# A graph network's relation walk: group numbers loaded one at a time under an outer product, and gathers signalled one gather later

## The diff under test

In `gather` the signal that the group before has landed moves from ahead of the third gather to ahead of the fourth. In the walk VectorE's body no longer loads eight numbers at a turn's start: the outer product of visit g + 1 is issued at the end of body g, and body g + 1 then begins with the two loads of one value each, the block of g and the group of g + 2, before it waits for the sum of visit g. The first outer product stands ahead of the loop. The other stages' loads and the order of the VectorE operations stay.

```diff
@@ gather
             for k in range(K):
-                if k == K // 2:
+                if k == K - 1:
                     if u:
                         land(i, u - 1)
@@ relation_walk, VectorE
-            here = []
-
             def body(i, u, last=False):
                 g = i * RING + u
-                if not u:
-                    here[:] = groups_of(nc, m, mybir.EngineType.DVE, i, 2 * RING)
-                need(dve, s("added"), g - 1)
-                outer(g, u, here[u])
                 any_before = u or not isinstance(i, int) or i
                 blk = block_of(m, dve, g - 1) if any_before else None
+                if not last:
+                    eg = dve.value_load(m.eg_i[0:1, bass.ds(g + 1, 1)], min_val=0, max_val=EG - 1)
                 need(dve, s("added"), g)
                 if not last:
-                    dots(g + 1, (u + 1) % RING, i + 1 if u < RING - 1 else i + 2, here[u + 1])
+                    dots(g + 1, (u + 1) % RING, i + 1 if u < RING - 1 else i + 2, eg)
                 if any_before:
                     collect(g - 1, (u + 1) % 2, blk)
                 if not last:
                     score(g + 1, (u + 1) % 2)
                     scaled(g + 1, (u + 1) % RING)
+                    outer(g + 1, (u + 1) % RING, eg)
             nc.vector.memset(m.big[:, 0:NB * ACC1], 0.0).then_inc(s("acc"), 1)
-            dots(0, 0, 1, groups_of(nc, m, mybir.EngineType.DVE, 0, 1)[0])
+            first = dve.value_load(m.eg_i[0:1, 0:1], min_val=0, max_val=EG - 1)
+            dots(0, 0, 1, first)
             score(0, 0)
             scaled(0, 0)
+            outer(0, 0, first)
             groups(dve, body, G // RING - 1)
```

## What the kernel has to compute

```python
x = h[src]; y = h[dst]
c = w_comp[etype]
xb = jnp.einsum('ei,bio->ebo', x, weight)
msg = jnp.einsum('eb,ebo->eo', c, xb)
x_hat = x @ A1_w.T + A1_b
y_hat = y @ A2_w.T + A2_b + rel_emb[etype]
a = jnp.tanh(jax.nn.relu(jnp.sum(x_hat * y_hat, axis=-1) / scale))
nei = jax.ops.segment_sum(a[:, None] * msg, dst, num_segments=N)
curr = h[src[last_e]] @ self_loop_weight
h_new = jnp.where((in_deg > 0)[:, None], nei + curr, 0)
```

## Baseline

| | us |
|---|---|
| median of 3 runs | 10178.83 |
| lowest and highest run | 10178.52, 10178.95 |
| profiled execution | 10187.42 |
| its span, first to last instruction | 10185.9 |
| TensorE matmul busy | 7426.0 |
| VectorE busy | 6327.8 |
| GpSimd busy | 4728.1 |

### Its profile

The page is one execution under the profiler, slowest core; times in us unless marked ns, Lnnn a source line. Parts: engine busy times, 40 slices in busy tenths (PEclk is TensorE's granted clock), DMA queues, the critical chain, the costliest instruction groups (busy, mean ns, idle before and its releaser), DMA issues. The chain is left out here.

```text
span 10185.9 us, 183728 instructions
## 1 busy us (share of the span) xinstructions
PE 7426.0 (73%) x30867; PEld 5623.9 (55%) x30868; DVE 6327.8 (62%) x11370; ACT 908.0 (9%) x3742; POOL 4728.1 (46%) x5670
## 2 busy tenths in 40 slices
PE   1899979788887877765666638966663896666388
PEld 1899969666666444421444426744442674444266
DVE  1333355666664677730577776767777676777777
ACT  0222211000001000000000001200000120000012
POOL 0777600555552788830477730047773005777300
PEclk9999999899997999976688869968886987888698
DMA  9444454444442233367477757457775645677564
GB/s 46 111 119 120 119 152 156 117 119 119 116 117 59 90 110 110 110 236 271 134 182 183 186 146 165 139 137 182 183 187 144 167 132 146 180 186 189 143 167 124
DMA packets 1717751, 1476.66 MB, mean 145 GB/s; under 512 B 951333, under 2 KB 1311774, under 8 KB 1717140
## 3 DMA queue, kind: packets, MB, share of 16 engines
q1 hardware_dynamic: 1437876, 949.34, 35.0%
q0 software_dynamic: 163424, 409.43, 16.0%
q10 hardware_dynamic: 116352, 116.73, 3.3%
HBM read 1110.02 MB, written 364.81 MB: 145 GB/s over the span
## 5 line engine op out<-in xcount | busy, mean ns | idle before, releaser
L620 POOL DMA_INDIRECT gx<-table_g,gi x2352 | 2226.4, 947 | 925.9 <-issue 662.7
L859 PE MATMUL ps<-rows,oh 128*128 x5280 | 1784.5, 478 | 1121.2 <-POOLq L597 763.2
L859 PEld LDWEIGHTS ps<-rows,oh 128*128 128x128 f32 x5280 | 1144.7, 234 | 1721.9 <-POOLq L597 987.5
L1196 PE MATMUL ps<-work,oh 128*128 128x273 f32 (+1 forms) x7040 | 1661.6, 405 | 295.7 <-DVE work L1150 260.6
L1196 PEld LDWEIGHTS ps<-work,oh 128*128 128x128 f32 x7040 | 1359.6, 228 | 596.7 <-issue 234.2
L1150 DVE TENSOR_TENSOR work<-rows,xl 128x1024 f32<-128x1024 f32 (+1 forms) x880 | 872.7, 992 | 470.5 <-PE ps L1196 270.6
L1383 PE MATMUL ps<-work,oh 128*128 128x272 f32 x3520 | 973.5, 436 | 245.8 <-issue 232.4
L736 DVE TENSOR_TENSOR work<-gx,ps 128x768 f32<-128x768 f32 x660 | 629.8, 954 | 809.7 <-PE ps L861 743.6
L593 POOL COPY gi<-src_i 128x16 int32 (+1 forms) x250 | 51.2, 205 | 2323.2 <-ACTq L694 1671.7
L620 POOL DMA_INDIRECT gx<-table_r,gi x784 | 742.0, 946 | 611.6 <-DVE work L1324 378.6
L1383 PEld LDWEIGHTS ps<-work,oh 128*128 128x128 f32 x3520 | 727.0, 212 | 413.9 <-issue 255.3
(11 more groups left out here) (291 smaller groups left out, 7834.5 us busy)
## 6 DMA issues: line engine op xcount, KB each, us to landing
oh<-hot_d SPq DMA_DIRECT2D x880, 256.0 KB, 2.7
oh<-hotT_d SPq DMA_DIRECT2D x660, 256.0 KB
big<-dense_d SPq DMA_DIRECT2D x96, 784.0 KB
dense_d<-big SPq DMA_DIRECT2D x588, 98.0 KB
dense_d<-big ACTq DMA_DIRECT2D x588, 98.0 KB, 1.7
hotT_d<-ohT SPq DMA_DIRECT2D x220, 256.0 KB
hot_d<-oh ACTq DMA_DIRECT2D x220, 256.0 KB, 2.0
ohT<-hotT_d SPq DMA_DIRECT2D x220, 256.0 KB, 2.9
```

The lines of the kernel that those rows point to most:

```text
L620: pool.indirect_dma_start(m.gx[:, u, k, 0:w], None, table, bass.IndirectOffsetOnAxis(m.gi[:, odd, u * K + k:u * K + k + 1].bitcast(U32), 0 ...
L859: ins = nc.tensor.matmul(to, turned, rows, start=True, stop=not adds)
L1196: ins = nc.tensor.matmul(sums(u), m.oh[:, u, k, :], rhs(u % 2)[:, k, :], start=(k == 0), stop=(k == K - 1))
```

## Forecast, written ahead of the run

No engine bounded the whole span; VectorE's register-load stall and TensorE's clock falls cost the walk, landing waits the attention stages. Walk -284, attention -140, first layer 0: -424 us, giving 9755 us, range 9715 to 9870.

## Measured

New time over old: 0.9604, so faster.

| | before | after |
|---|---|---|
| median of the runs, us | 10178.89 (4 runs) | 9781.58 (4 runs) |
| lowest and highest run, us | 10178.52, 10201.42 | 9766.78, 9792.56 |
| profiled execution and its span, us | 10187.42, 10185.9 | 9781.80, 9780.3 |

The changed kernel is faster: ratio 0.9604, 95% interval 0.9592 to 0.9617. The forecast was 9755 us with a range from 9715 to 9870.

The account below looks back on a forecast made before the run.

Parts of the forecast that it names:

- The stall and the clock: Walk: VectorE's 189.9 us idle in register loads at turn starts goes, and with it TensorE's half-clock sums behind it.
- the ring's own: Walk: half of the 108 fetch waits, 0.42 us each, come from TensorE's two-visit cycle rather than from clock falls.
- The rival in which the clock still falls once a turn: Walk: TensorE's half-clock sums stay, keeping 109 us of loss; 9864 us, chance 0.08.
- The cover: Walk: both one-value loads hide under the 2.29 us outer product; if not, 0.8 us more per visit, 9861 us, chance 0.08.
- the ring through TensorE: Walk: outer product, sum, queued fetch and dots form a two-visit cycle that sets the pace, 4.9 us per visit.
- the long first block: Walk: where visits and gathers run one to one, GpSimd at 5.1 us a group may set the pace; 8 us added.
- The alternation of steps: Walk: outer products would come 4.6 and 5.1 us apart in turn.
- The signal in the attention stages: g0 to g2: later signal ends the late starts of third gathers, 159 us in all; 140 us gained, ends 0 and 159.
- slots and turn heads: g0 to g2: waits for a slot, next in line, were let eat 19 us of the 159 us gain.
- the half of that rival: g0 to g2: SyncE's release of stored rows sets the pace and half the gain goes; 9825 us, chance 0.12.
- t: First layer's logits: third gathers already on time, so the later signal gains 0 us, ends -2 and +20.
- The slower rival: Held signal delays consumers while GpSimd waits for a slot, each wait growing by 1.25 us; 10458 us, chance 0.03.

Follow-up runs that it names:

- e3: Kernel before, plus four spare TensorE matmuls of 512 columns during the stall at each turn's start; median 10073.82 us.
- e7: Changed kernel with TensorE fetching the walk's destination rows two visits ahead instead of one; median 9712.41 us.
- e4: Kernel before with the walk's eight-load replaced by one-value loads, one ahead of every outer product and one under it; median 9983.08 us.
- e5: Changed kernel with the landing signal behind the fourth gather instead of ahead of it; median 9754.98 us.
- e6: Changed kernel with a group's landing signal given only ahead of the second gather of the group two later; median 9780.52 us.
- e8: Changed kernel run once more, unaltered; median 9762.87 us.
- e1: Changed kernel with the landing signal back ahead of the third gather, so only the walk's part; median 9882.69 us.
- e2: Kernel before with only the landing signal moved ahead of the fourth gather, the walk's loop as before; median 10060.68 us.
- e9: Changed kernel with both the signal behind the fourth gather and the fetch two visits ahead; median 9688.91 us.

## Looking back

### Why the prediction was right

**The stall and the clock** were read rightly, in mechanism and size. The "issue" row of 189.9 us is gone, and the forecast put 109 us on the falls of the clock; e3 gave back 111 us with the stall untouched. (The prediction says that half of the 108 waits are the ring's own, but takes 0.42 us off each; e3's 39.6 us in 107 pieces show the second to be right.) The rival in which the clock still falls once a turn is out: sums take 3.90 us throughout, but for the walk's first.

**The cover** holds. The trace after has 302 and 305 ns for the two loads, and e7's dots start 2.21 us behind the outer product. The price of a lost cover was put at 0.8 us per load; e4 measured 0.66. The Trainium skill, "DMA: Bandwidth & Descriptors", section "Latency and other measured facts", has a floor of about 600 ns for `tensor_load`; no trace here agrees for the load by itself (302 ns), though what an exposed one costs VectorE together with its register operation, 0.66 us, lies near that figure.

**What is late next** was the ring through TensorE, as forecast, and e7 shows it by opening it. Its size was a little off: 4.9 us per visit and 8 us for the long first block made 1081 us, and 1061.5 were measured. Of the 19 us, (4.9 - 4.825) x 219 = 16 are the ring, which takes 19.3 us per turn in the trace after, 4.825 per visit, in all turns but a few. The other 3 are what is left of the 8 us. GpSimd did set the pace in part of the first block, but only in visits 30 to 39: the two turns there take 20.1 and 19.8 us, 1.3 us more together. The first turn takes 3.4 us more, which the prediction did not have: its first sum runs mostly at the lower clock (6.90 us), and the dots of visit 2 wait for the fetch behind it (the 4.0 us in the row of waits). The alternation of steps that the prediction named is seen early in the walk; near its middle it evens out to 4.77 and 4.82.

**The signal in the attention stages**: no third gather is late, none of it came back at the fourth, and 126 us of the 159 were gained instead of 140. The term that was mis-sized is that of slots and turn heads. It was put at 19 us and came to 159 - 126 = 33, most of it at the first gathers of groups (28.4 + 29.0 + 29.7 against 19.6 + 17.2 + 19.2, 31 us more). About half of that, 16 us, are waits that the profile gives to VectorE's read and SyncE's release; some 17 us more lie at first gathers inside a turn, for which it names no releaser. If those are slots too, which the order of the queue suggests and no row shows, slots are next in line as the prediction said; they took a fifth of the gain, not the half of that rival.

**t** was put at nothing, with bounds of -2 and +20, and gave 8.9 us: outside these bounds. The reason given, that third gathers are on time, is right for nearly all: 12 of 196 were late, by 4 us in all. The other 5 us went from first and second gathers, which is the gain that e5 then shows more of in g.

**The slower rival** would have needed consumers that need a group within 2.4 us of a slot's release. No run shows such a ring: even two gathers of delay (e6) leave the kernel at 9780.52 us.

**What the sum left out** is 33.5 us in two stages that the change doesn't touch. 20.5 are the smoothing loop's other pace, which is no effect of the change (e8). The 13.0 in the last step of the relational layer are the earlier fall of the clock (12.9 us more of busy TensorE): that step takes 181 to 183 us in the two profiles of the changed kernel, e1, e5, e6 and e7, 168 to 172 in the kernel before, e2, e3 and e4, and 173.3 in e9, whose walk is the shortest. A shorter walk alone therefore doesn't decide it, and what does is open.

So the 26.6 us between forecast and median are: 19 and 9 better than forecast in the walk and in t, 14 worse in g, 33.5 worse in stages outside the sum, all in the profiled execution, whose span came out 405.6 us shorter instead of 424; and the rest is that the medians stand otherwise to the profiles than before (9781.58 to 9781.80 now, 10178.83 to 10187.42 before). e8's profile, at the loop's faster pace, has a span of 9761.6 us, 424.3 below that of before: the sum as predicted, though by errors that cancel.

### What to carry to other kernels

An "issue" idle once per loop turn has two prices: its own time, and that of the engine which it leaves idle, if that engine's clock falls; look at the first instruction behind the gap, and price both. Two register loads of one value cost nothing here behind an instruction of 2.29 us, and one cost 0.66 us in the open: see whether loads can go under such cover before thinking of fewer loads. Whether the eight-load would have done as well there was not run; its stall, 3.49 us, is longer than that cover. A wait in a queue that paces its stage belongs where what it waits for has mostly arrived; moving it one step later is cheap to try, and the next wait in line (here slots) says how much of the gain stays.

### What the runs showed of the hardware that was not expected

- The smoothing loop's two paces. In the slower one VectorE's `TENSOR_SCALAR` takes 343 ns in the mean and GpSimd's 785, in the faster one 408 to 414 and 771 to 774; GpSimd is the busiest engine of that loop (961 of 1093 us in the first profile after), and the execution in which VectorE is quicker is the longer one. Single GpSimd operations tell more: in e8 95 of 100 take 771 ns or less, in the first profile after the median is 770 too, but the slowest twentieth takes 829 or more. Of the eleven profiles, five had the slower pace (1092 to 1093 us) and six the faster (1072 to 1075). What makes an execution fall into one or the other was not tried.
- The fall of the granted clock behind the walk. From some 7 us after the walk's last outer product on, TensorE is shown as busy without a break (24.00 of 24 us in the stretch from 2882 to 2906 of the trace after), and the clock nevertheless goes from 1.00 to 0.50 (1.2 GHz): 24.9 us after that outer product in the kernel before, 9.6 us after it in the changed one, and 19.6 in e9. What brings the fall, and why it comes earlier, was not tried.
- Idle stretches of TensorE of 0.5 us at most visits and 1.1 us once per turn (e4) leave the walk's clock at 0.99, where the long idle stretch (3.92 us in the earlier trace rows) brought a fall in every turn.
